# One-core attention block and block-quantised FFN: vector helpers split into single operations, all engine orders laid out anew

### What does this kernel compute?

```python
# x: (2, 2048, 256) f32; 16 heads of 16; Wqkv (768,256), Wproj (256,256), w_fc (1024,256), w_proj (256,1024)
qkv = einsum('btc,ec->bte', x, Wqkv) + bqkv
q, k, v = split(qkv, 3)                      # q, k scaled, then elu(.) + 1
k_cumsum, kv_cumsum = cumsum(k, axis=1), cumsum(k * v, axis=1)
denom = clip(einsum('bthd,bthd->bth', q, k_cumsum), 1e-3, None)
x = layernorm(x + (q * kv_cumsum / denom) @ Wproj.T + bproj)

def block_quant(v):                          # blocks of 32 along the last dimension
    e = floor(log2(max(amax(|block|), tiny)));  scale = exp2(e - 3)
    return round(block / scale) * scale
h = gelu(block_quant(x) @ block_quant(w_fc).T + b_fc)
out = layernorm(x + block_quant(h) @ block_quant(w_proj).T + b_proj)
```

### What was edited?

The same operations on the same tile shapes are issued. Helpers that held chains are split into one function for each operation, waits stand between the calls, and waits that other waits already imply are left out. The loops are written out, and each engine gets a new order in which operations of other chunks often stand between the links of a chain; the order differs from step to step. The first matmul of `down`, the bias, is a call of its own, which may stand some calls ahead of the rest. Projections and transposes of chunk 0 and the placing of the second layer norm on ACT are also ordered anew. The core of the diff (of each engine's order, one stretch):

```diff
-            def powers(amax, pow2, inv, groups, s_amax, s_pow, s_inv, n):
-
+            def block_max(dst, src, done):
+                nc.vector.tensor_reduce(dst, src, AX_X, ALU.max, apply_absolute_value=True).then_inc(done, 1)
+
+            def power_of_max(pow2, amax, groups, done):
                 top = amax.bitcast(U16).rearrange("p (g o) -> p g o", o=2)[:, :, 1:2]
-                wait(dve, s_amax, n)
                 nc.vector.tensor_scalar(pow2.bitcast(U16), top.broadcast_to([P, groups, 2]), EXPONENT_BITS, None,
-                                        ALU.bitwise_and).then_inc(s_pow, 1)
-                wait(dve, s_pow, n)
+                                        ALU.bitwise_and).then_inc(done, 1)
+
+            def grid_factor(inv, pow2, done):
                 nc.vector.tensor_scalar(inv.bitcast(U16), pow2.bitcast(U16)[:, :, 0], -1.0, float(TO_GRID),
-                                        ALU.mult, ALU.add).then_inc(s_inv, 1)
+                                        ALU.mult, ALU.add).then_inc(done, 1)
...
+            def h_max(n, t):
+                block_max(h_amax[:, t], h[:, t].rearrange("p (g j) -> p g j", j=BLOCK_K), s_hamax)
+
+            def h_power(n, t):
+                power_of_max(h_pow[:, t], h_amax[:, t], HB, s_hexp)
+
+            def h_factor(n, t):
+                grid_factor(h_inv[:, t], h_pow[:, t], s_hinv)
...
# DVE: chunk 3 through attention, chunk 2 through the FFN (the loop's step before, calls of the middle)
-                n = s
-                mean_var_2(n)
-                n = s + 2
-                denominator(n)
-                n = s + 1
-                h_exponents(n, 0)
-                n = s + 2
-                attention_out(n, 0)
-                attention_out(n, 1)
-                n = s + 1
-                quantise_h(n, 0)
-                h_exponents(n, 1)
...
+            clip_den(3)
+            dve.wait_ge(s_den, 4)
+            reciprocal(3)
+            stats_2(ALL)
+            dve.wait_ge(s_h, 18)
+            h_max(2, 0)
+            dve.wait_ge(s_hamax, 9)
+            h_power(2, 0)
+            dve.wait_ge(s_num, 7)
+            dve.wait_ge(s_recb, 7)
+            attention_out(3, 0)
+            dve.wait_ge(s_num, 8)
+            dve.wait_ge(s_recb, 8)
+            attention_out(3, 1)
+            dve.wait_ge(s_hexp, 9)
+            h_factor(2, 0)
+            aggregate_2(ALL)
+            dve.wait_ge(s_h, 20)
+            h_max(2, 1)
+            dve.wait_ge(s_hamax, 10)
+            h_power(2, 1)
+            mean_var_2(ALL)
+            dve.wait_ge(s_hround, 9)
+            quantise_h(2, 0)
+            dve.wait_ge(s_h, 22)
+            h_max(2, 2)
+            dve.wait_ge(s_hexp, 10)
+            h_factor(2, 1)
...
# PE
+            def down_bias(n, t):
+                nc.tensor.matmul(down_ps, ones_k[:, :], bias_rows[:, HID + C:], start=True, stop=False)
+
             def down(n, t):
-                nc.tensor.matmul(down_ps, ones_k[:, :], bias_rows[:, HID + C:], start=True, stop=False)
                 slot = (4 * n + t) % HT
-                wait(pe, s_hT[slot], 16 * ((4 * n + t) // HT + 1))
...
-                wait(pe, s_r2, 4 * n + 2)
-                down(n, 2)
-                n = s + 2
-                wait(pe, s_f[1], 2 * n + 2)
-                project(n, 2, 1, abank[1])
...
+            pe.wait_ge(s_kv, 7)
+            project(3, 0, 1, abank[0])
+            pe.wait_ge(s_r2, 6)
+            down_bias(1, 2)
+            pe.wait_ge(s_hT[0], 48)
+            down(1, 2)
+            pe.wait_ge(s_f[1], 8)
+            project(3, 2, 1, abank[1])
...
# GpSimd, the end of the loop's step before, and the same stretch after
-                round_h(n, 2)
-                n = s + 2
-                scale_shift_1(n)
-                n = s + 1
-                round_h(n, 3)
...
+            pool.wait_ge(s_hinv, 20)
+            round_h(4, 3)
+            pool.wait_ge(s_ve1, 6)
+            rstd_1(ALL)
+            pool.wait_ge(s_rs1, 6)
+            shift_1(ALL)
```

More of the change, by code:

```diff
@@ L69, in block_kernel @@
     WARM_UP = 20
+    BIASES = 3
     HT = 3
@@ L127, in block_kernel @@
         rec_wide = sb("rec_wide", [P, TILES, C])
-        r1 = sb("r1", [P, TILES, C])
+        r1_sb = sb("r1", [P, TILES, C])
+        r1 = [r1_sb[:, t] for t in range(TILES)]
         negmean1 = sb("negmean1", [P, TILES])
@@ L318, in _ @@
-            for s in range(STEPS):
-                step(s)
+            sp.wait_ge(s_xq, 2)
+            turn_xq(1)
+            sp.wait_ge(s_hq, 5)
+            turn_hq(1, 0)
+            sp.wait_ge(s_hq, 6)
+            turn_hq(1, 1)
+            sp.wait_ge(s_r1, 6)
+            load(4)
+            sp.wait_ge(s_o, 1)
+            store(0)
+            sp.wait_ge(s_hq, 7)
+            turn_hq(1, 2)
+            sp.wait_ge(s_hq, 8)
+            turn_hq(1, 3)
+            sp.wait_ge(s_xq, 3)
+            turn_xq(2)
@@ new lines, in _ @@
+            sp.wait_ge(s_hq, 9)
+            turn_hq(2, 0)
+            sp.wait_ge(s_hq, 10)
+            turn_hq(2, 1)
+            load(5)
+            sp.wait_ge(s_hq, 11)
+            turn_hq(2, 2)
+            sp.wait_ge(s_xq, 4)
+            turn_xq(3)
+            sp.wait_ge(s_hq, 12)
+            turn_hq(2, 3)
+            sp.wait_ge(s_hq, 13)
+            turn_hq(3, 0)
+            store(1)
+            sp.wait_ge(s_r1, 10)
+            load(6)
+            turn_hq(3, 1)
+            sp.wait_ge(s_o, 3)
@@ new lines, in _ @@
+            store(2)
+            sp.wait_ge(s_hq, 15)
+            turn_hq(3, 2)
+            sp.wait_ge(s_hq, 16)
+            turn_hq(3, 3)
+            sp.wait_ge(s_xq, 5)
+            turn_xq(4)
+            sp.wait_ge(s_hq, 17)
+            turn_hq(4, 0)
+            sp.wait_ge(s_hq, 18)
+            turn_hq(4, 1)
+            sp.wait_ge(s_hq, 19)
+            turn_hq(4, 2)
+            sp.wait_ge(s_hq, 20)
+            turn_hq(4, 3)
+            load(7)
+            store(3)
+            sp.wait_ge(s_xq, 6)
@@ L447, in _ @@
[L447 to L454, removed]
+            pool.wait_ge(s_ksum, 5)
+            q_times_ksum(2, 0)
+            pool.wait_ge(s_xinv, 2)
+            round_x(1, ALL)
+            pool.wait_ge(s_f[0], 6)
+            q_times_ksum(2, 1)
+            pool.wait_ge(s_kvsum, 5)
+            q_times_kvsum(2, 0)
@@ L553, in copy_xqT_first, with norm_1, norm_2 @@
-            def copy_xqT_first(n):
-                act.wait_ge(s_xqT_ps, 1)
+            def norm_1(n, ts):
+                for t in range(ts.start, ts.stop):
+                    last = nc.scalar.activation(x1[:, n % 2, t], r1[t], ACT.Identity, bias=shift1[:, t:t + 1], scale=rstd1[:, t:t + 1])
+                last.then_inc(s_x1, 1)
+            def norm_2(n):
+                for t in range(TILES):
+                    last = nc.scalar.activation(o_sb[:, t], r2[:, t], ACT.Identity, bias=shift2[:, t:t + 1], scale=rstd2[:, t:t + 1])
+                last.then_inc(s_o, 1)
@@ L654, in _ @@
-            for s in range(STEPS):
-                step(s)
+            act.wait_ge(s_h_ps, 5)
+            gelu(0, 2, 0)
+            act.wait_ge(s_h_ps, 6)
+            gelu(0, 2, 1)
+            act.wait_ge(s_qkv[1], 5)
+            relu_negative(2, 1, 0, abank[0])
+            act.wait_ge(s_h_ps, 7)
+            gelu(0, 3, 0)
+            act.wait_ge(s_h_ps, 8)
+            gelu(0, 3, 1)
+            act.wait_ge(s_relu[1], 5)
+            exponential(2, 1, 0)
+            act.wait_ge(s_qkv[0], 5)
@@ L824, in mean_var, with stats_1, stats_2, aggregate @@
+            def stats_1(ts):
+                for t in range(ts.start, ts.stop):
+                    last = nc.vector.bn_stats(stats1[:, t], r1[t])
+                last.then_inc(s_st1, 1)
+            def stats_2(ts):
+                for t in range(ts.start, ts.stop):
+                    last = nc.vector.bn_stats(stats2[:, t], r2[:, t])
+                last.then_inc(s_st2, 1)
+            def aggregate(mv, stats, ts, done):
                 for t in range(ts.start, ts.stop):
                     last = nc.vector.bn_aggr(mv[:, t], stats[:, t])
-                last.then_inc(s_mv, 1)
@@ L893, in _ @@
+            dve.wait_ge(s_qkv[2], 1)
             multiply_kv(0, 0, bbank[1])
-            sum_kv(0, 0, 0)
+            dve.wait_ge(s_w_exp, 1)
+            w_factor(0)
+            dve.wait_ge(s_qkv[2], 2)
+            multiply_kv(0, 1, dbank)
+            dve.wait_ge(s_kv, 1)
+            sum_kv(0, 0)
+            dve.wait_ge(s_w_inv, 1)
+            w_scale(0)
+            dve.wait_ge(s_den_ps, 1)
+            clip_den(0)
+            dve.wait_ge(s_den, 1)
+            reciprocal(0)
+            sum_kv(0, 1)
@@ L987, in _ @@
-            for s in range(STEPS):
-                step(s)
-            residual_2(4, 0, 0)
+            dve.wait_ge(s_hexp, 3)
+            h_factor(0, 2)
+            dve.wait_ge(s_h, 8)
+            h_max(0, 3)
+            dve.wait_ge(s_proj, 3)
+            residual_1(1, 0)
+            dve.wait_ge(s_hamax, 4)
```

(329 more changed lines are left out.)

1874 lines of the change are left out of this document (1287 added, 587 removed).

### What does the profiler show before the change?

The page is one execution under the profiler, slowest core; times in us unless marked ns, Lnnn a source line. Parts: engine busy times, 40 slices in busy tenths (PEclk is TensorE's granted clock), DMA queues, the critical chain, the costliest instruction groups (busy, mean ns, idle before and its releaser), DMA issues.

```text
span 273.3 us, 3668 instructions
## 1 busy us (share of the span) xinstructions
PE 240.0 (88%) x1204; PEld 143.4 (52%) x1204; DVE 238.9 (87%) x513; ACT 151.0 (55%) x246; POOL 155.0 (57%) x118
## 2 busy tenths in 40 slices
PE   7999889997999899989999899989999989838761
PEld 7546636653566446644656356644664455524340
DVE  1398997998998999899989999899989997978962
ACT  2663277745556851855475754685285646332823
POOL 1076466575376656476566737675647656655851
PEclk9999999999999999999999999999999997979997
DMA  6940020036202473227304490238224530642022
GB/s 155 365 97 2 0 78 1 2 70 155 46 0 38 77 193 42 38 39 190 81 0 77 114 160 0 41 64 205 38 36 44 110 83 0 65 90 78 0 79 77
DMA packets 49474, 20.70 MB, mean 76 GB/s; under 512 B 38960, under 2 KB 49200, under 8 KB 49456
## 3 DMA queue, kind: packets, MB, share of 16 engines
q1 hardware_dynamic: 47824, 20.20, 32.7%
q10 hardware_dynamic: 1632, 0.27, 0.6%
HBM read 7.35 MB, written 4.19 MB: 42 GB/s over the span
## 4 chain that ended last, share of the span: by engine, by line
DVE 56%; PE 25%; DMA 8%; POOL 4%; issue 3%; ACT 2%; SPq 1%; ACTq 0%; POOLq 0%; DVEq 0%
DVE vbank L857 12%; PE abank L1116 8%; DVE hq L758 7%; DVE vbank L821 6%; PE dbank L1193 5%; DVE kvsum L799 4%; DMA h<-in_L_ffn_w_fc_dram 4%; POOL h_round L380 3%; PE hbank L1184 3%; DVE r L815 3%; DVE r L869 3%; DVE vbank L834 3%; DMA xqT<-xq 2%; DVE h_pow L750 2%; DVE kf L782 2%
## 5 line engine op out<-in xcount | busy, mean ns | idle before, releaser
L1116 PE MATMUL abank<-xT,WqkvT 128*128 128x512 f32 x176 | 81.6, 599 | 3.6 <-DVE kf L782 2.2
L380 POOL TENSOR_TENSOR h_round<-h,h_inv 128x1024 f16<-128x1024 f32 x32 | 66.5, 2079 | 31.2 <-DVE h_inv L753 28.5
L527 ACT ACTIVATE h<-hbank 128x512 f32<-128x512 f32 x64 | 36.7, 595 | 51.3 <-PE hbank L1184 51.0
L1116 PEld LDWEIGHTS abank<-xT,WqkvT 128*128 128x128 f32 x176 | 31.1, 190 | 36.2 <-issue 23.7
L857 DVE TENSOR_REDUCE vbank<-h 128x32 f32<-128x1024 f32 x32 | 39.1, 1221 | 1.6 <-ACT h L527 1.5
L349 POOL TENSOR_TENSOR qk<-qf,ksum 128x512 f32<-128x512 f32 x16 | 23.5, 1469 | 29.4 <-DVE ksum L794 18.6
L1184 PE MATMUL hbank<-w_fcT,xqT 128*128 128x512 bf16 x128 | 39.1, 387 | 0.0
L521 ACT ACTIVATE expz<-abank,zbias_neg 128x512 f32<-128x512 f32 x30 | 20.6, 687 | 31.9 <-PE abank L1116 31.4
L1193 PE MATMUL dbank<-w_prT,hT 128*128 128x256 bf16 x256 | 34.4, 279 | 1.9 <-DMA hT<-hq 1.3
L1148 PE MATMUL bbank<-WprojT,y 128*128 128x256 f32 x128 | 32.0, 380 | 0.0
L1193 PEld LDWEIGHTS dbank<-w_prT,hT 128*128 128x128 bf16 x256 | 25.2, 100 | 9.5 <-issue 3.3
(11 more groups left out here) (102 smaller groups left out, 357.4 us busy)
## 6 DMA issues: line engine op xcount, KB each, us to landing
x_sb<-in_L_attn_x_dram SPq DMA_DIRECT2D x8, 512.0 KB, 3.9
out_dram<-o_sb SPq DMA_DIRECT2D x7, 512.0 KB, 3.5
h<-in_L_ffn_w_fc_dram SPq DMA_DIRECT2D x1, 1024.0 KB, 9.6
h<-in_L_ffn_w_proj_dram SPq DMA_DIRECT2D x1, 1024.0 KB, 11.1
Wqkv_sb<-in_L_attn_Wqkv_dram SPq DMA_DIRECT2D x3, 256.0 KB, 6.3
out_dram<-o_sb SPq DMA_DIRECT2D x4, 128.0 KB, 1.7
hT<-hq SPq DMA_TRANSPOSE x28, 3.1
Wproj_sb<-in_L_attn_Wproj_dram ACTq DMA_DIRECT2D x1, 256.0 KB, 7.2
```

The lines of the kernel that those rows point to most:

```text
L380: nc.gpsimd.tensor_tensor(h_round[:, t % 2].rearrange("p (g j) -> p g j", j=BLOCK_K), h[:, t].rearrange("p (g j) -> p g j", j=BLOCK_K), h_ ...
L527: nc.scalar.activation(h[:, t, half * HALF:(half + 1) * HALF], hbank[half][:, :], ACT.Gelu).then_inc(s_h, 1)
L1116: last = nc.tensor.matmul(ps[:, :], WqkvT[:, k, e * P:(e + 1) * P], xT[:, k], start=(k == 0), stop=(k == CC - 1))
```

### How fast was the old version?

| what | value |
|---|---|
| median of 3 executions | 276.22 us (276.06 to 279.74) |
| span of the profiled execution, first to last instruction | 273.3 us; its own device time is not listed apart from the three above |
| PE matmul busy | 240.0 us, 88% |
| DVE busy | 238.9 us, 87% |
| GpSimd (POOL) busy | 155.0 us, 57% |
| ScalarE (ACT) busy | 151.0 us, 55% |
| mean granted TensorE clock | 0.982 |
| chain that ended last, by engine | DVE 56%, PE 25%, DMA 8%, POOL 4%, issue 3%, ACT 2% |

### What was expected?

DVE (28.25 us of a 29.8 us period) and PE (27.81 us) bound the loop together. 1.1 us a step gives 7.5 us, start and end 0.5 us: 276.2 - 8.0 = 268.2 us, range 262 to 275.

### What happened to the run time?

The edit cost 1.7% of the run time.

The changed kernel took 281.71 us (median of 4, 279.59 to 282.25); the kernel before, with one more run beside it, 276.73 us (median of 4). The ratio is 1.017, with a 95% interval of 1.012 to 1.022: slower by 5.0 us, where 268.2 us was forecast.

A forecast was written before the change was run, and what follows sets the result against it.

The forecast's parts named there:

- the space between them: Gaps between DVE operations in the loop, all the change can take out: together 1.4 us a step, taken as 1.1.
- the maximum of another tile now stood ahead of the first quantisation: On DVE in the loop, this takes most of the wait for GpSimd: 0.4 us a step.
- Start and end: First k feature no longer waits behind the weight maximum, last second norms move earlier: 0.5 us on both.
- A link that waits for its neighbour: A dependent DVE neighbour costs about 0.11 us; about 9 of about 18 go, 1.0 us a step.
- The strongest way to the other side: Orders of PE, ACT and DVE misfit, PE stands 1 us more each step: about 282 us; over 2% slower 0.10.

### Why was the prediction wrong?

**The main cause.** The new order put 16-bit operations of the vector engine behind the start of large GpSimd operations, and there they stand still until GpSimd is done. That took more than the closer packing gave, and the kernel became 5.0 us slower instead of 8.0 us faster (what the lower clock has in this is weighed below). The stretched groups together took 17.4 us more than before: quantisation of h 918 ns instead of 685, 32 times; of x 938 instead of 679, seven times; factor of h 320 instead of 209, 32 times; factor of the weights 412 instead of 195 and scaling of their powers 2304 instead of 195, twice each. With most of those places moved by one or two neighbours, and PE and ACT left in the new order, vector busy time fell by 11.8 us and the kernel took 269.6 us, 12.1 us less. The reverse, one such swap in each of six steps of the old kernel, added 7.8 us to the vector engine and 7.4 us to the time.

**The step that failed.** The forecast took the operations' own durations as given ("the change removes no operation, so it can only take out the space between them") and counted only the space. A duration in a profile is measured beside particular neighbours. The old order had the quantisation start 0.17 us ahead of GpSimd's next rounding (146.95 against 147.12 us), where GpSimd took 2.28 us, and 1.90 us where nothing overlapped; the trace showed this, and it was not weighed. The forecast even counted as a gain that the maximum of another tile now stood ahead of the first quantisation. As a way of filling a wait for GpSimd it is one, and these waits fell from 3.5 to 1.3 us; but once the quantisation comes later, GpSimd is often in its next operation, a rounding in nine of the 13 held quantisations and a product of q in four.

**Start and end.** The forecast put a gain of 0.5 us on both. The reciprocal of the second chunk came at 51.64 us instead of 47.95, 3.7 us later, and from the last chunk's reciprocal to the end it took 48.3 us instead of 46.2. With only the two scalings of the weight powers put early, the second chunk's reciprocal came at 48.61 us. The loop's six steps between gained 5.2 us in the first three (27.4, 28.8 and 29.0 us, before 30.8, 29.6 and 29.9) and lost 5.8 in the last three (31.3, 33.8 and 29.5 us, before 29.8, 29.6 and 29.4).

**What was right: the space.** A link that waits for its neighbour was priced at 0.11 us, about nine fewer a step. Counted instruction by instruction between 45 and 235 us, the vector operations that start 0.00 to 0.06 us behind the end of the one ahead fell from 106 to 40, ten fewer in each of the 6.4 steps, and those that overlap it rose from 247 to 311. The overlaps sum to 26.1 us instead of 21.0, the small gaps to 1.3 instead of 3.6: 7.4 us gained, about 1.2 us a step, against 1.0 forecast. In the kernel with the standing places moved the same first three steps last 27.4, 27.6 and 27.6 us. The whole of it comes to 7.7 us under the kernel before, beside 8.0 forecast; but that is another order, not the one that was to be predicted, and the nearness of the two numbers is partly luck, as that kernel has standstills of its own and a lower clock.

**The rule that bears on the links.** The Trainium skill's page "VectorE: DVE Perf Modes", section "Rules for kernel authors", says that for chained vector operations one should minimise the number of operations and not of semaphores, since the drain happens regardless. The trace differs for the start of the next operation, and the measurement decides here: behind an independent neighbour it starts 0.08 us before the recorded end, behind a dependent one 0.03 us after it, and 66 fewer such links went with 7.4 us.

**The rule that bears on the standstill.** On the page "SBUF — State Buffer", section "Who interferes with whom", the Trainium skill says that the vector engine and GpSimd share a pair of SBUF ports as an exclusive lock, that whichever instruction issues first has it for its whole length, and that on the vector side copy, cast and tensor_scalar, which can enter two-port modes, and tensor_tensor with both inputs in SBUF are concerned, tensor_reduce never. The traces agree for the large operations: the quantisations with two SBUF inputs and the 16-bit factors and scalings are stretched up to the end of GpSimd's rounding or product, and each one stretched by over 0.12 us, in all five traces, began while GpSimd was at work. The block maximum is not stretched (1219 ns against 1221), nor is the power of a block, which reads PSUM (217 against 225), nor the feature operation whose large inputs come one from PSUM and one from SBUF (0.75 us beside a rounding). They differ for GpSimd's small power of the layer norm (128x4, both inputs in SBUF, recorded as 1.01 us): six quantisations began beside it in the changed kernel and took 0.68 to 0.69 us. Here the measurement decides: not every GpSimd operation that is ahead holds the vector engine for its recorded length. Why this one doesn't stays open.

**The strongest way to the other side, as forecast.** It named a late residual and PE standing 1 us more in each step, ending at 282 us; the time came near that for another reason, which is luck. PE's waits for the residuals that free the shared bank of the down projections were 12.6 us before and 7.7 us after.

**The clock.** The forecast had no term for it. The mean granted clock fell from 0.982 to 0.939, which is (1 - 0.939) x 2 x 279.7 = 34 us at 1.2 GHz in the profiled execution against 10 us before; over four runs of the changed kernel the median is 0.942, over 13 runs of the kernel before 0.969. What that is worth can only be estimated: among 13 runs of the kernel before, the fastest (275.1 us) had 0.980 and the slowest (279.0 us) 0.962, and among four of the changed kernel 279.6 us went with 0.957 and 282.3 with 0.939, so 1.5 to 2.2 us go with each hundredth, and 0.027 less with some 4 to 6 us. That is as much as the whole loss of 5.0 us against the kernel before, so at an equal clock the two kernels might take about the same time; what the clock can't explain is the missing gain. The kernel with the standing places moved had 0.957, also under the 0.969 of the kernel before, and was 7.7 us faster than it; of its 12.1 us against the changed kernel, some 2 to 3 us go with the clock by the same estimate and 9 to 10 don't. The swap in the old kernel cost 7.4 us, with its steps longer by about a microsecond each at full clock.

The low clock is partly a consequence of the standstill and partly of PE's new order. At the start PE stood still for 3.16 us ahead of the broadcast of the reciprocals; with the two weight scalings put early it was 1.49 us, the clock between 27 and 31 us rose from 0.55 to 0.86, and the time fell by 3.5 us; in the old order, with a reciprocal as late (24.75 against 24.81 us), PE had four projections to do in between and stood still for 0.38 us. The kernel with the standing places moved still has 20 us at 1.2 GHz, and a step of 32.3 us with 2.8 us of waits of the vector engine for GELU. What PE's new order costs in that step, and how the 3.5 us divide between the standstill and the clock, stays open; no kernel was run with only PE's order changed.

### What carries over to other kernels?

Before reordering an engine, list which of its operations share something with another engine, and read each one's duration together with what runs beside it: a duration that an order holds down by a start 0.2 us earlier is not the operation's own. On the vector engine beside a large GpSimd operation, put an operation with two SBUF inputs, or a 16-bit tensor_scalar in SBUF, directly behind the instruction that releases GpSimd, with nothing between, or behind GpSimd's end. In this kernel an interleaving of dependent chains was worth about 0.11 us a link, so one standstill of 1.3 to 1.8 us eats twelve to sixteen of them.

### What did the runs show of the hardware that was not expected?

An operation of 0.17 us took 1.50 us, and one of 0.2 us 2.63 us, with no idle time shown: the vector engine's record counts a blocked operation as busy. The length of the standstill is what is left of GpSimd's operation (33.38 + 2.63 = 36.01 us against GpSimd's end at 35.97), whatever the size of the blocked one. A quantisation still takes 0.55 us after that end, of its 0.69. GpSimd loses in the same way where the vector engine was first: its rounding took 2.28 us instead of 1.90 with 0.52 us of a quantisation left at its start, and a product of q took 2.25 us instead of 1.26 with 1.12 us left of a weight quantisation. The small power on 128x4 did not hold a quantisation at all (0.68 us beside it, six times).

The clock can follow such a thing: PE was busy for 0.5 of 3 us while it waited for the reciprocals behind a scaling held up for 1.8 us, with 1.2 GHz there and over most of the next 4 us; with the scaling early it was busy for 1.75 of those 3 us, and the clock was 0.61 there and 0.86 behind.
